# Two DMA issue queues and six buffers for the weight-mean pass, in place of one queue and two buffers

**Profile.** The page is one execution under the profiler, slowest core; times in us unless marked ns, Lnnn a source line. Parts: engine busy times, 40 slices in busy tenths (PEclk is TensorE's granted clock), DMA queues, the critical chain, the costliest instruction groups (busy, mean ns, idle before and its releaser), DMA issues.

```text
span 8063.5 us, 49096 instructions; the slowest of 8 cores (8008.1 to 8063.5 us)
## 1 busy us (share of the span) xinstructions
PE 3222.4 (40%) x13138; PEld 1319.5 (16%) x13138; DVE 4177.1 (52%) x3305; ACT 3082.2 (38%) x2971; POOL 180.3 (2%) x343
## 2 busy tenths in 40 slices
PE   2100002112022988889988810000145245163176
PEld 0000000000001433333333300000012012021022
DVE  3722223755847444444444433467777666667622
ACT  1022222122132333343343355455666466546511
POOL 2000000000000000000000000000000000000000
PEclk7555555555556999999999955555577577576688
DMA  4266651001011222222222256411235234243333
GB/s 71 73 247 249 209 189 63 21 21 42 0 39 52 94 94 94 94 99 94 95 99 94 89 165 194 146 57 60 84 115 170 66 130 136 96 136 99 128 112 115
DMA packets 217459, 853.69 MB, mean 106 GB/s; under 512 B 34656, under 2 KB 34656, under 8 KB 159840
## 3 DMA queue, kind: packets, MB, share of 16 engines
q1 hardware_dynamic: 120240, 604.05, 22.0%
q10 hardware_dynamic: 64512, 167.80, 5.5%
q0 software_dynamic: 32432, 78.70, 4.0%
HBM read 694.24 MB, written 167.77 MB: 107 GB/s over the span
## 4 chain that ended last, share of the span: by engine, by line
DVE 49%; DMA 17%; ACT 17%; issue 7%; PE 6%; POOL 1%; ACTq 1%; DVEq 1%; SPq 0%; POOLq 0%
DVE zt L80 16%; DMA ub<-u_sp 5%; DMA wmean<-wgvt 5%; ACT wqt L80 4%; ACT wqs L80 4%; DMA wmean<-woutT 3%; DVE res L80 3%; DVE paby L80 3%; DVE accW L80 3%; PE pout L1330 3%; DVE Mx L80 3%; DMA wo_r<-woutT 3%; DVE sg_t L80 2%; DVE u_r L80 2%; DVE gc_t L80 2%
## 5 line engine op out<-in xcount | busy, mean ns | idle before, releaser
L1330 PE MATMUL pout<-q_r,qo_r 128*128 128x512 bf16 x4096 | 915.8, 387 | 1125.5 <-DMA qo_r<-qo_sp 589.6
L1032 PE MATMUL pvg<-q,qwv 128*128 128x512 bf16 x4096 | 1034.2, 411 | 375.6 <-DVE u_r L80 214.4
L80 DVE SCALAR_TENSOR_TENSOR zt<-mq,zt 128x1024 f32<-128x1024 f32 x896 | 1098.2, 1226 | 160.6 <-DVE zt L80 158.4
L80 ACT ACTIVATE mq<-zt,pbh 128x1024 f32<-128x1024 f32 x896 | 1028.8, 1148 | 229.7 <-DVE zt L80 226.8
L1037 PE MATMUL pvg<-q,qwg 128*128 128x512 bf16 x4096 | 925.8, 379 | 0.0
L80 ACT ACT_TABLE_LOAD x82 | 105.2, 1283 | 1507.5 <-DVE q L80 404.3
L1330 PEld LDWEIGHTS pout<-q_r,qo_r 128*128 128x128 bf16 x4096 | 404.7, 99 | 1641.0 <-issue 1181.7
L1032 PEld LDWEIGHTS pvg<-q,qwv 128*128 128x128 bf16 x4096 | 422.8, 104 | 956.3 <-issue 549.6
L80 DVE TENSOR_REDUCE accW<-wmean 128x1 f32<-128x2048 f32 (+1 forms) x128 | 224.4, 1753 | 665.0 <-DMA wmean<-wgvt 389.0
L80 ACT ACTIVATE wabs<-wmean 128x2048 f32<-128x2048 f32 (+1 forms) x128 | 189.8, 1483 | 902.6 <-DMA wmean<-wgvt 620.8
L1037 PEld LDWEIGHTS pvg<-q,qwg 128*128 128x128 bf16 x4096 | 400.8, 98 | 483.3
(11 more groups left out here) (145 smaller groups left out, 3748.3 us busy)
## 6 DMA issues: line engine op xcount, KB each, us to landing
wmean<-wgvt SPq DMA_DIRECT2D x128, 1024.0 KB, 6.2
wld<-wgvt SPq DMA_DIRECT2D x128, 1024.0 KB, 5.0
qo_r<-qo_sp SPq DMA_DIRECT2D x128, 1024.0 KB, 5.5
wmean<-woutT SPq DMA_DIRECT2D x128, 512.0 KB, 4.2
u_sp<-u_r ACTq DMA_DIRECT2D x64, 1024.0 KB, 3.9
wo_r<-woutT SPq DMA_DIRECT2D x128, 512.0 KB, 4.0
ub<-u_sp POOLq DMA_DIRECT2D x256, 256.0 KB, 5.6
qo_sp<-qo_t ACTq DMA_DIRECT2D x128, 256.0 KB, 2.5
```

The lines of the kernel that those rows point to most:

```text
L80: r = f(*a, **kw)
L1032: t.matmul(pvg[:, 2 * q * TS:(2 * q + 1) * TS], qwv[:, r * 2048 + k * 128:r * 2048 + (k + 1) * 128], q1[:, (ts * DC + k) * TS:(ts * DC + k ...
L1330: last = t.matmul(pout[:, d * TS:(d + 1) * TS], qo_r[:, base + d * 128:base + (d + 1) * 128], rhs, start=(j == 0), stop=(j == HC - 1))
```

**Old kernel.**

- median of 3 runs: 8064.02 us (8040.89 to 8092.5)
- the profiled execution's own time, and its span: 8065.05 us, 8063.5 us
- spans of the 8 cores in it: 8008.1 to 8063.5 us
- busy over the span: PE, DVE, ACT, POOL: 3222.4, 4177.1, 3082.2, 180.3 us
- share of the ending chain in loads of wmean: 5% (w_gv) and 3% (w_out)
- first and last start of a load of wmean: 108.0 us, 1224.2 us
- first load of the next stage (wo_s): 1235.26 us

**Computes.**

```python
# layer: x = layernorm(x + scan_ffn(x)); x = layernorm(x + bit_ffn(x))
def _weight_quant(w):
    scale = 1.0 / jnp.maximum(jnp.mean(jnp.abs(w)), EPS)
    q = jnp.clip(jnp.round(w * scale), -1.0, 1.0) / scale
    return w + jax.lax.stop_gradient(q - w)
def _bitlinear(x, w):
    return jnp.einsum('bsd,od->bso', _act_quant(x), _weight_quant(w))
...
gv = _bitlinear(h, w_gv)          # w_gv  (16384, 2048) float32
value, gate = jnp.split(gv, 2, axis=-1)
u = value * jax.nn.silu(gate)
out = _bitlinear(u, w_out)        # w_out (2048, 8192) float32
```

**Change tried.** The buffer grows from two tiles to six, three for ACT and three for DVE, with one semaphore for each. SP now issues only the even tiles, and waits only for ACT; GpSimd issues the odd tiles, and waits only for DVE. The scratch output of ACT shrinks from two tiles to one (the second was never used). The arithmetic and the split of tiles between ACT and DVE stay as they were.

```diff
-    rW0 = DRing(st, nc, "rW0", 2)
+    rW0 = DRing(st, nc, "rW0", 6)
...
-    wmean = aw.enter_context(nc.sbuf_tensor("wmean", [128, 2 * 2048], F32))
-    wabs = aw.enter_context(nc.sbuf_tensor("wabs", [128, 2 * 2048], F32))
+    wmean = aw.enter_context(nc.sbuf_tensor("wmean", [128, 6 * 2048], F32))
+    wabs = aw.enter_context(nc.sbuf_tensor("wabs", [128, 2048], F32))
...
-            sc.wait_ge(rW0.sems[0].h, 16 * (i // 2 + 1))
+            e = i // 2
+            sl = 2 * (e % 3)
+            sc.wait_ge(rW0.sems[sl].h, 16 * (e // 3 + 1))
             sc.activation(out=wabs[:, 0:width],
-                          in_=wmean[:, 0:width],
+                          in_=wmean[:, sl * 2048:sl * 2048 + width],
                           func=AF.Abs, accum_out=accW[:, i:i + 1])
...
-            v.wait_ge(rW0.sems[1].h, 16 * (i // 2 + 1))
+            o = i // 2
+            sl = 2 * (o % 3) + 1
+            v.wait_ge(rW0.sems[sl].h, 16 * (o // 3 + 1))
             v.tensor_reduce(out=accW[:, i:i + 1],
-                            in_=wmean[:, 2048:2048 + width],
+                            in_=wmean[:, sl * 2048:sl * 2048 + width],
                             axis=AX.X, op=ALU.add, apply_absolute_value=True)
...
         s.wait_ge(sMM.h, tok_zg)
         for i, (src, width) in enumerate(w0_tiles):
-            if i >= 2:
-                if i % 2 == 0:
-                    s.wait_ge(sA.h, abase_w0 + (i - 2) // 2 + 1)
-                else:
-                    s.wait_ge(sV.h, vbase_w0 + (i - 2) // 2 + 1)
-            rW0.inc(i, s.dma_start(out=wmean[:, (i % 2) * 2048:(i % 2) * 2048 + width],
-                                   in_=src))
+            if i % 2:
+                continue
+            e = i // 2
+            sl = 2 * (e % 3)
+            if e >= 3:
+                s.wait_ge(sA.h, abase_w0 + (e - 3) + 1)
+            rW0.inc(sl, s.dma_start(out=wmean[:, sl * 2048:sl * 2048 + width],
+                                    in_=src))
+
+    @blk.gpsimd
+    def _(g):
+        g.wait_ge(sMM.h, tok_zg)
+        for i, (src, width) in enumerate(w0_tiles):
+            if i % 2 == 0:
+                continue
+            o = i // 2
+            sl = 2 * (o % 3) + 1
+            if o >= 3:
+                g.wait_ge(sV.h, vbase_w0 + (o - 3) + 1)
+            rW0.inc(sl, g.dma_start(out=wmean[:, sl * 2048:sl * 2048 + width],
+                                    in_=src))
```

**Forecast.** The prediction took one-buffer round trips to bound the weight-mean pass, and the DMA rate (310 GB/s) after the change. The pass ends near 760 instead of 1230 us: 8064 - 470 = 7594 us, range 7510 to 7710.

**Outcome.** The kernel now needs 5.8% less time.

The changed kernel takes 7597.16 us (median of 10 runs, 7582.38 to 7637.07) against 8082.96 us before on the same chips (10 runs). The ratio is 0.9417, 95% interval 0.9394 to 0.944: faster, by 486 us. The prediction was 7594 us.

A forecast was written before the change was run, and what follows sets the result against it.

The forecast's parts named there:

- The pass was bound by round trips of one buffer per engine: Weight-mean pass, 340 to 1230 us: each engine loads (6.2 us), sums, loads again, with DMA engines 0.69 and 0.59 busy.
- The scan stood idle because SP issues in tile order: Scan, 140 to 340 us: SP stands behind DVE's first odd tile, so nothing is loaded and ACT does nothing.
- The new bound is the DMA rate, 310 GB/s with eight cores reading: Weight-mean pass after the change: loads stay the limit, a 1 MB tile arriving in 3.4 us against sums of 1.9 and 2.3.
- The estimate of 357 GB/s at full use: DMA rate in the weight-mean pass, scaled up from 246 GB/s at 0.69 busy; 310 was taken as lying between.
- the end that the prediction gave for 357 GB/s: Weight-mean pass: it would end near 690 us at that rate, against near 760 at the 310 GB/s taken.
- One flat rate up to the end of the pass: Weight-mean pass from 340 us: the other 130 MB of 201 MB take 420 us at 310 GB/s, ending near 760 us.
- Nothing behind the pass changes: Work after the weight-mean pass: it stays as it was, so the 470 us gained in the pass is kept.
- The gain comes off the time before: Whole kernel: the 470 us saved in the weight-mean pass is taken from 8064 us, giving 7594 us.
- The way to lose: GpSimd's loads at 28.4 us each: Odd tiles, three in flight: 9.5 us each, 1212 us from 340, kernel 8385 us; chance of slower by over 1%: 0.02.

**Why the prediction was right.**

The main cause: the weight-mean pass ended 451 us sooner (at 766.9 instead of 1218.0 us, mean of the eight cores), because three buffers per engine keep enough loads in flight to fill the DMA engines, and because ACT's loads no longer stand in line behind DVE's during the scan. The kernel got 486 us faster by the medians, and 465 us in the two profiled executions (mean of the cores' spans, 8041.6 and 7576.2 us). Each row of this table is a kernel that ran; the end of the pass and the work behind it are means over its eight cores. The ratio is that of its time to the kernel before, measured beside it; the runs fall into three sets, in which the kernel before took 8082.96, 8061.89 and 8074.84 us, so the ratios compare where the medians don't.

| kernel | pass ends, us | rest, us | ratio |
|---|---|---|---|
| before: one buffer per engine, one stream in tile order | 1218.0 | 6824 | 1 |
| two streams, one buffer per engine | 1281.1 | 6818 | 1.0074 |
| three buffers per engine, one stream in tile order | 921.9 | 6821 | 0.9624 |
| three buffers per engine, two streams, ACT held back until the scan ends | 925.1 | 6838 | 0.9641 |
| the change: three buffers per engine, two streams | 766.9 | 6809 | 0.9417 |
| three buffers per engine, one hardware queue, three odd tiles and 72 even ones first | 757.2 | 6817 | 0.9422 |
| the change, with half of each tile's columns summed | 761.5 | 6827 | 0.9434 |
| two buffers per engine, two streams | 884.7 | 6825 | 0.9591 |

- *The pass was bound by round trips of one buffer per engine.* Right. Three buffers alone, with the old order, raised the rate after the scan from 246 to 321 and 344 GB/s and ended the pass 296 us sooner.
- *The scan stood idle because SP issues in tile order.* Right, and worth 155 to 158 us once there are three buffers. The prediction treated the two parts as one sum. They are not independent: the streams alone, with one buffer each, ended the pass 63 us later than before, although ACT ran ahead. DVE's 128 round trips stayed, and each grew by 0.49 us (its waits for tiles were 714.8 us in all against 652.2, means of the cores). The trace has GpSimd start its issue 0.50 us after the sum that it waits for, where SP started within 0.1 us. That is read from the traces, not tested by itself.
- *The new bound is the DMA rate, 310 GB/s with eight cores reading.* Right in kind until ACT has its last tile: with half of every sum left out the pass ended only 5.4 us sooner, so the engines that sum are not the bound while both streams run. The size was a little low. The trace shows 323 GB/s in the scan and 332 and 340 GB/s up to 600 us, at a DMA share of 0.97 to 1.01; one 1 MB tile for ACT took 3.34 us where 3.4 was forecast. The Trainium skill (DMA: Bandwidth & Descriptors, Specifications) puts the HBM limit of one core at about 358 GB/s; the highest window shown here, 344 GB/s, lies 4% under it. Whether HBM or the DMA engines themselves bind, no run here tells. The estimate of 357 GB/s at full use, scaled up from 246 GB/s at a DMA share of 0.69, was too high: at a share of 1.00 the windows have 330 to 344 GB/s. And the end that the prediction gave for 357 GB/s, near 690 us, is a slip of the sum: (201 - 78 - 3) MB at 357 GB/s take about 337 us from 340, so 677.
- *One flat rate up to the end of the pass.* This step was wrong, and the rate that was set too low hid it. ACT has its last tile at 601 us. DVE's stream then runs alone, with three tiles of 0.5 MB in flight and not six: at 245 GB/s to 700 us and at 227 GB/s from there to its last load at 767 us. The small tiles alone don't explain it, because with three buffers per engine and one stream in tile order, where both engines summed 0.5 MB tiles to the end, the rate was 330 GB/s (800 to 900 us). With two buffers per engine the lone stream had only 172 GB/s. On the slowest core 9 MB had come in the 32 us before 140 us (at 280 GB/s) and 65 MB in the scan's next 200 us, so 128 of the 201 MB were left at 340 us. At 335 GB/s they would have taken 382 us; they took about 432, where the prediction had 420. A rate set too low and a tail left out cancelled. That the forecast end of the pass, 760 us, is only 7 us from the mean of 766.9 is luck.
- *Nothing behind the pass changes.* Right within what can be told: the rest took 6824 us before and 6809 us after, and 6817 to 6838 us in the other kernels, none of which touches it. The 14 us between before and after are less than the 21 us among those others and are not put down to the change.
- *The gain comes off the time before.* The prediction took 470 us from 8064 us, the median of three runs. Measured were 486 us from 8082.96 us, the median of ten. Both figures came out 16 to 19 us larger and cancelled, so that 7594 and 7597.16 us lie 3 us apart says little of how good each was. Of the 486 us, 451 are the pass and 14 the rest behind it, by the means of the cores; the other 21 are that the slowest core lay further above the mean before (22 us) than after (9), and how far each profiled execution lay under its median (18 and 11).
- *The way to lose: GpSimd's loads at 28.4 us each.* It did not come. The 1 MB loads of the software queue landed in 11.1 us (median), most of them while both streams shared the rate, and the 0.5 MB ones in 4.7 us in the tail. The 28.4 us was the median of 16 loads of x that were issued together and that also convert to bf16; it was no measure of a plain load with three in flight. How much of it was queueing no run separates.
- *The second queue.* The prediction said nothing of it as a source of rate. A kernel with SP alone, on one hardware queue, gained as much (ratio 0.9422 against 0.9417), its pass ending 10 us sooner, and with ACT held back two queues ended the pass 3 us from one. The Trainium skill says the same (DMA: Bandwidth & Descriptors, Issuing engines are not separate DMA queues): all issuers share the same 16 DMA engines, so that a second one saves only time to issue. On the rate the runs agree. Time to issue was not saved but lost, by the 0.50 us ahead of each GpSimd issue that waits for a sum; with one buffer each it cost 63 us, with three it is mostly hidden. What the second issuer does here is to order: it is the simple way to keep one engine's wait from holding up the other's loads.

**What to carry to other kernels.**

When a streaming stage has idle compute and idle DMA engines at once, count the buffers on each consumer before anything else: size the stage by bytes at the full rate, and see whether each consumer has enough loads in flight to reach it. When several consumers share one issuing stream, look for the longest time in which one of them cannot consume; everything issued behind it waits that long. Splitting the stream cures that only with enough buffers: alone, it can cost more than it gives, as here by 63 us. If one issuer can be given a fixed order that no consumer holds up, a second issuer isn't needed. And price the end, when one consumer is through and the other runs alone.

**What the runs showed of the hardware.**

- One hardware queue with six buffers, on eight cores at once, read at 344 GB/s (500 to 600 us, DMA share 1.00). A hardware and a software queue together read at 340 and 341 GB/s.
- One stream alone, by what was in flight at most (1 MB loads issued by SP, 0.5 MB loads by GpSimd; the time of the sums is in it): 0.5 MB read at 88 GB/s, 1 MB in one load at 147, 1 MB in two loads at 172 to 175, 1.5 MB in three at 227 to 233, 2 MB in two at 268, 3 MB in three at 323.
- An issue on GpSimd that waited for a DVE sum started 0.50 us after the sum's end; on SP it started within 0.1 us. The issue itself took 0.53 us on GpSimd and 0.33 us on SP.
- The median landing time was no measure of speed: 1 MB loads from SP landed in 6.2 us at 246 GB/s before, and in 7.5 us at 323 GB/s in the scan after.
- A third buffer per engine still paid: from two to three per engine the pass ended 118 us sooner, even though two per engine already reached 311 GB/s with both streams running. With two in place of three the rate fell from 323 to 268 GB/s where ACT's stream ran alone, and only from 332 and 340 to 311 and 304 GB/s where both ran.
- DVE's scan took no longer while ACT's loads ran at 323 GB/s beside it: 189.24 us busy in 200 us, against 189.36 us with no loads at all.
